# The transposed ternary weights leave the score banks by ScalarE

### What does this kernel compute?

```python
q = (x @ Wq.T).reshape(b, t, N_HEADS, HEAD_DIM)
kv_latent = x @ Wkv_down.T
k = (kv_latent @ Wk_up.T).reshape(b, t, N_HEADS, HEAD_DIM)
v = (kv_latent @ Wv_up.T).reshape(b, t, N_HEADS, HEAD_DIM)
attn = softmax(einsum('bqhd,bkhd->bhqk', q, k) * HEAD_DIM ** -0.5)
out = einsum('bhqk,bkhd->bqhd', attn, v).reshape(b, t, 2048) @ Wo.T
...
wq = clip(round(w / mean(abs(w))), -1, 1) * mean(abs(w))      # each of three 4096 x 1024
xq = clip(round(xn * s), -128, 127) / s ; s = 127 / max(abs(xn), each row)
ffn = bitlinear(silu(bitlinear(xn, w_gate)) * bitlinear(xn, w_up), w_down)
return x + attention(xn) + ffn
```

### What was edited?

The copy of the transposed weight tile moves from VectorE's program to ScalarE's. VectorE had it at the position of the transposes; ScalarE has it two positions on, behind that position's exponential. Signals and waits on it (the ring's next user of the bank, the store) follow it to ScalarE's semaphore; where the tile stands on TensorE and in the ring stays.

```diff
--- before.py
+++ after.py
@@ -308,7 +308,7 @@
                 return v_max.at(e[1])
             if e[0] == "mean":
                 return v_own.at(("bvec", e[1]))
-            if e[0] == "q":
+            if e[0] in ("q", "w"):
                 return a_misc.at(e)
             return v_misc.at(e)
 
@@ -743,18 +743,10 @@
             def shared_out(e):
                 b = slot_of(e)
                 ve.wait_ge(*p_misc.at(e))
-                if e[0] == "bias":
-                    qb, p = divmod(e[1], 4)
-                    for half in range(2):
-                        r = LR * (1 - half)
-                        i = ve.tensor_copy(qe(qb, p, half)[r:r + 1, :], bank(b)[r:r + 1, :])
-                else:
-                    j = e[1]
-                    if j >= 2:
-                        ve.wait_ge(*d_ws[j % 2].at(j - 2))
-                    elif j == 0:
-                        ve.wait_ge(*p_tr.at(("wo", 7, 1)))
-                    i = ve.tensor_copy(wts[j % 2], tbank(b))
+                qb, p = divmod(e[1], 4)
+                for half in range(2):
+                    r = LR * (1 - half)
+                    i = ve.tensor_copy(qe(qb, p, half)[r:r + 1, :], bank(b)[r:r + 1, :])
                 i.then_inc(*v_misc.up(e))
 
             for g in range(POS):
@@ -770,7 +762,7 @@
                 for e in misc_at.get(g, []):
                     if e[0] == "mean":
                         mean(e[1], slot_of(e))
-                    elif e[0] != "q":
+                    elif e[0] == "bias":
                         shared_out(e)
 
 
@@ -950,6 +942,15 @@
                     if e[0] == "q":
                         ac.wait_ge(*p_misc.at(e))
                         queries_out(e[1], slot_of(e)).then_inc(*a_misc.up(e))
+                for e in misc_at.get(g - 2, []):
+                    if e[0] == "w":
+                        j = e[1]
+                        ac.wait_ge(*p_misc.at(e))
+                        if j >= 2:
+                            ac.wait_ge(*d_ws[j % 2].at(j - 2))
+                        elif j == 0:
+                            ac.wait_ge(*p_tr.at(("wo", 7, 1)))
+                        ac.activation(wts[j % 2], tbank(slot_of(e)), AF.Copy).then_inc(*a_misc.up(e))
                 hu, r = divmod(g2 - 34, 32)
                 if r == 0 and 0 <= hu < 64:
                     ac.wait_ge(*p_pv.at((hu, 31)))
@@ -1089,7 +1090,7 @@
                 gp.dma_start(out=wsb[j % 3], in_=pass_w[j][0]).then_inc(*d_wb[j % 3].up(j, 16))
 
             def w_store(j):
-                gp.wait_ge(*v_misc.at(("w", j)))
+                gp.wait_ge(*a_misc.at(("w", j)))
                 gp.dma_start(out=pass_w[j][1], in_=wts[j % 2].rearrange("pp (c t) -> pp c t", t=128)).then_inc(
                     *d_ws[j % 2].up(j, 16))
```

### What did one profiled run look like?

How to read it: one execution, slowest core, us unless ns; L and a number is a source line. 1 busy time by engine, 2 the same in 40 slices (tenths; PEclk the granted TensorE clock), 3 DMA queues, 4 the chain that set the end, 5 groups by cost and what they waited for, 6 DMA issues and landing times.

```text
span 3463.5 us, 55228 instructions; the slowest of 8 cores (3428.3 to 3463.5 us)
## 1 busy us (share of the span) xinstructions
PE 3150.1 (91%) x15854; PEld 1288.6 (37%) x15854; DVE 2054.9 (59%) x2540; ACT 1862.4 (54%) x3051; POOL 1220.0 (35%) x798
## 2 busy tenths in 40 slices
PE   2569999999999999999989799999999996899999
PEld 1423333333333333333323344444444443344444
DVE  3678778787887887787875355555555553111111
ACT  3728777777777777676768345555555543000000
POOL 4166776657767666656653000000000000011110
PEclk7769999899999999898999899999999998999999
DMA  9933333233333222222261422222222223645453
GB/s 226 268 101 86 94 92 86 73 83 99 85 86 95 55 58 54 50 50 54 54 150 22 124 55 56 55 49 44 56 55 56 56 50 101 175 132 153 136 148 116
DMA packets 376474, 314.92 MB, mean 91 GB/s; under 512 B 295232, under 2 KB 319808, under 8 KB 376192
## 3 DMA queue, kind: packets, MB, share of 16 engines
q0 software_dynamic: 55152, 176.84, 17.9%
q1 hardware_dynamic: 304400, 117.76, 15.2%
q10 hardware_dynamic: 16640, 16.78, 1.7%
HBM read 240.42 MB, written 79.82 MB: 92 GB/s over the span
## 4 chain that ended last, share of the span: by engine, by line
PE 82%; ACT 5%; DMA 4%; issue 4%; DVE 2%; SPq 1%; ACTq 1%; POOL 0%; DVEq 0%; POOLq 0%
PE psF L579 16%; PE psF L567 13%; PE psF L610 12%; PE psF L653 12%; PE psF L619 11%; PE psF L529 9%; DMA arC<-Wg 2%; ACT arB L944 2%; PE psF L592 2%; PE psF L457 2%; PE psF L643 1%; PE psF L520 1%; DVE smf L733 1%; DMA arB<-Wq 1%; ACT arB L934 1%
## 5 line engine op out<-in xcount | busy, mean ns | idle before, releaser
L733 DVE TENSOR_REDUCE smf<-psF 128x2 f32<-128x1024 f32 x1024 | 1234.3, 1222 | 306.3 <-PE psF L529 282.9
L944 ACT ACTIVATE arB<-psF 128x512 bf16<-128x512 f32 x2048 | 1139.7, 601 | 413.8 <-PE psF L567 385.9
L567 PE MATMUL psF<-arB 128*128 128x512 bf16 (+1 forms) x2048 | 810.4, 401 | 9.7 <-ACT arB L944 7.9
L579 PE MATMUL psF<-arB 128*128 128x512 bf16 x2048 | 788.6, 405 | 31.0 <-ACT arB L944 20.4
L529 PE MATMUL psF<-arB 64*128 64x512 bf16 x2048 | 426.8, 412 | 83.8 <-ACT arB L873 62.8
L619 PE MATMUL psF<-arB 128*128 128x512 bf16 x2048 | 486.0, 381 | 7.8 <-DMA arB<-wuT_d 7.5
L610 PE MATMUL psF<-arA,arB 128*128 128x512 bf16 x2048 | 488.6, 382 | 1.7 <-ACT arB L934 1.7
L653 PE MATMUL psF<-arB,arA 128*128 128x512 bf16 x2048 | 452.8, 382 | 30.7 <-DMA arB<-wdT_d 27.6
L834 DVE TENSOR_TENSOR arC<-psF,arC 128x512 f32<-128x512 f32 x256 | 176.8, 691 | 420.7 <-PE psF L619 388.5
L1007 ACT ACTIVATE arC<-psF,smf 128x512 f32<-128x512 f32 x256 | 175.5, 686 | 415.9 <-PE psF L610 414.8
L1109 POOL TENSOR_SCALAR sw<-arC,smf 128x1024 bf16<-128x1024 f32 x96 | 356.9, 3718 | 15.2 <-DVE smf L716 10.5
(11 more groups left out here) (120 smaller groups left out, 2269.2 us busy)
## 6 DMA issues: line engine op xcount, KB each, us to landing
arC<-Wg POOLq DMA_DIRECT2D x64, 512.0 KB, 6.4
arC<-Wu POOLq DMA_DIRECT2D x64, 512.0 KB, 5.1
arC<-Wd POOLq DMA_DIRECT2D x64, 512.0 KB, 5.3
hqT_d<-p1b SPq DMA_DIRECT2D x32, 1024.0 KB, 8.5
arA<-hqT_d SPq DMA_DIRECT2D x32, 1024.0 KB, 7.4
arC<-x SPq DMA_DIRECT2D x32, 512.0 KB, 9.1
arC<-x POOLq DMA_DIRECT2D x32, 512.0 KB, 7.2
y<-arC POOLq DMA_DIRECT2D x32, 512.0 KB, 6.8
```

What stands on the lines that cost most here:

```text
L567: pe.matmul(bank(4 + g2 % 3), latE[half][0:rows, kt * 128:(kt + 1) * 128], qe(qb, p, half)[0:rows, :], start=True, stop=True).then_inc(*p_ ...
L579: pe.matmul(bank(7), latV[hu % 2][:, kt, :], pT[(32 * hu + kt) % 8], start=(kt == 0), stop=(kt == 31)).then_inc(*p_pv.up((hu, kt)))
L733: ve.tensor_reduce(mx[n % 2].rearrange("pp (x c) -> pp c x", c=8)[:, c, j * 2: j * 2 + 2], bank(slot_of(("p1", k1)), 2).rearrange("pp (h k ...
L944: ac.activation(pT[g2 % 8], bank(4 + g2 % 3), AF.Exp).then_inc(*a_exp.up(g2))
```

### How long did it take before?

| | us |
|---|---|
| times of three runs | 3461.57, 3700.03, 3751.24 |
| median | 3700.03 |
| profiled execution, its own time | 3465.06 |
| its span (slowest core) | 3463.5 |
| TensorE busy | 3150.1 (91%) |
| VectorE busy | 2054.9 (59%) |
| ScalarE busy | 1862.4 (54%) |
| GpSimd busy | 1220.0 (35%) |

### Faster or slower?

Run time went up by 4.1%.

| | before | after |
|---|---|---|
| times, us | 3461.57, 3465.55, 3700.03, 3751.24 | 3600.22, 3826.89, 3829.61, 3923.51 |
| span of the profiled execution, us | 3463.5 | 3598.7 |
| median span of the cores of each die, us | 3452.0, 3444.5 | 3588.1, 3582.5 |
| TensorE busy, us | 3150.1 (91%) | 3170.6 (88%) |
| VectorE busy, us | 2054.9 (59%) | 1994.1 (55%) |

The changed kernel is slower: 1.0409 times the kernel before, with a 95% interval of 1.0343 to 1.0474, which is about 142 us on 3465 us. A fifth execution of the changed kernel took 3609.91 us and is in the ratio too. The times above 3650 us, two of the four before and three of the four after, are executions in which a die's granted TensorE clock was lower, whatever the kernel, and the ratio leaves them out; the profiled executions are not of them.

The account below looks back on a forecast made before the run. It took TensorE as the attention's limit, only just. Waits of 1.5 us at 92 copies made 138 us; with a quarter back, about +100 us on 3465 us gave 3565 us, 8 times in 10 between 3490 and 3635 us.

Parts of the forecast that it names:

- the wait that carries it: Attention: TensorE waits for the copy's bank at the score pair three positions on, 1.5 us for each of 92 copies, 138 us.
- the waits behind the query copies: Attention: ScalarE takes query copies out of a score bank three positions late; TensorE waited 28 times 2.1 us, 58.3 us.
- 0.4 us off: Attention, each copy's wait: 1.9 us less 0.4 us, for standing one position earlier with two more matmuls on TensorE meanwhile.
- A quarter I expect back, since VectorE and ScalarE catch up during the stall: Attention: a quarter of the 138 us of waits is recovered, leaving about +100 us.
- ScalarE's 98 us of work: Attention: 96 copies at 1016 ns each give ScalarE about 98 us more work, which now lies on the path.
- The strongest case against me: Attention: VectorE is the hidden pacer, busy over 80%; copies fit ScalarE's idle time, 66 us come off in part, 3430 us.

### Why was the prediction right in kind and too small in one term?

The main cause of the outcome: ScalarE makes the copy two positions behind the transposes, behind two further exponentials in its queue, so the score bank comes free only after the pair of first scores that needs it is due. TensorE, the limiting engine of the attention, stood still at all 96 copies, 133.5 us in all, and the kernel became about 142 us slower (1.0409, 1.0343 to 1.0474). With the same ScalarE copies two positions earlier these waits were 2.9 us and the ratio 1.0041; with the copies back on VectorE but as late, it was 1.0240. So the place in the queue decides most of the loss. What the change of engine adds depends on the place: 0.4% at the early one, 1.7% (1.0240 to 1.0409) at the late one.

- **The direction, and the wait that carries it, were right.** I forecast slower, with TensorE waiting at the pair three positions on, as it does behind the query copies. The trace shows that wait, and hardly another that grew: waits on exponentials fell from 28.3 to 20.0 us. In ScalarE's queue a copy whose input is ready for 2 us still waits for the exponentials ahead of it. The Trainium skill, "PSUM — Partial Sum Buffer", section "Engine vs sequencer instructions", says that the queues of ScalarE and VectorE are strictly first in, first out; by that rule, the trace agrees (transposes done at 924.55 us, copy at 926.49 us).
- **The size of one wait was nearly right.** I worked 1.5 us out of the waits behind the query copies, with 0.4 us off because the new copy stands one position earlier, and measured 1.39 us. Some of that is luck: moving the ScalarE copy one position further up took 0.83 us off each wait (1.39 to 0.56 us), not 0.4, so another part of the sum was too small. I counted 92, leaving out four that stand ahead of the first exponentials; those four waited too, 96 in all. The product hardly differs: 138 us forecast, 133.5 us measured.
- **What failed is the term behind it: "A quarter I expect back, since VectorE and ScalarE catch up during the stall".** I took 35 us off the 138 and forecast +100 us, 3565 us. On balance nothing came back. Catching up gains only where TensorE had been waiting, and there was little of that to shorten: in the attention its idle time grew by 122 us against 133.5 us of waits on the copy, so 12 us came back, 8 of them at the exponentials. But TensorE was also busy 23 us longer for the same work (1585.18 and 1608.20 us, at a granted clock of 0.92 and 0.91), which was not in the sum. Whether that belongs to the change is open, as cores of the same profiled execution differ as much (0.91 to 0.93). VectorE's room is worth nothing: a kernel with no copy on any engine took 1.0015 times the kernel before (0.9985 to 1.0045). VectorE used the stall to stand still: its idle time ahead of the maxima grew from 306.3 to 515.6 us over the run. With the term at zero the forecast would have been 3603 us; the profiled execution took 3600.22 us, inside my range of 3490 to 3635 us. The median of the four times, 3828.25 us, lies far outside it; the range had no room for such times, though two of the three times of before that I had were 3700.03 and 3751.24 us.
- **I priced ScalarE's 98 us of work only through the bank, and that left a cost out of sight.** With an idle copy of that shape on ScalarE at the changed kernel's place, and no bank held, the kernel took 1.0168 times the time before (1.0123 to 1.0213), 58 us, through exponentials that come late: 88.2 us of waits on them in place of 28.3. With VectorE's copy late and ScalarE untouched the kernel lost 83 us. The two prices add up to 141 us and the changed kernel lost 142, but that is no sign that they add. On the six cores with nearly all TensorE records, its mean idle time from 206 us to the first feed-forward copy grew by 54 us with the load alone (121.5 to 175.9), by 102 us with the late VectorE copy (to 223.7), and by 121 us with both in one (to 242.1), less than the 157 us of the sum; and TensorE's busy time was 23 us shorter than before with the late VectorE copy (1578.5 and 1555.7 us), which hides part of its cost. In the changed kernel's trace the waits on exponentials don't grow, so late exponentials seem to fall inside the waits for the bank; that is my reading. What is shown is that each alone costs less than both.
- **The strongest case against me fell.** It was that VectorE paces the attention unseen, being busy over 80% of the stretch from 300 to 1850 us, and that the time comes down to 3430 us. VectorE was busy for just under 80% of it (1238 of 1550 us), it waits for TensorE's pairs, and without the copies nothing got faster. The Trainium skill, "Perfetto Trace Analysis", section "Optimizing Scalar/DVE Operations", says that moving work from VectorE to ScalarE may make sense where VectorE is saturated. This trace had no such case: TensorE waited 12.4 us for maxima in the whole attention of the kernel before.

### What carries over to other kernels?

When a copy out of a shared PSUM bank moves to another engine, price the moment at which the bank comes free, not the busy time: find the next user of the bank, count what stands between in the new engine's queue, and compare it with what TensorE has to do meanwhile. If the engine must be changed, put the copy as early in the new queue as its input allows; here two places in the program were worth 3.7% of the time with ScalarE (1.0041 to 1.0409) and 2.4% with VectorE, and the change of engine at the early place 0.4%. Relief for an engine that the bottleneck didn't wait for gained nothing here, so don't book it, and don't book a recovery either unless the trace shows waits that it could shorten.

### What did the runs show of the hardware?

For 128x1024 bf16 out of the score banks ScalarE took 1019 ns and VectorE 692 ns, so the move makes each copy 0.33 us longer as well. ScalarE's copy of that shape from SBUF took 1048 ns. TensorE stood still for some 120 us more, and its granted clock hardly differed: in the attention it was 0.92 before (206 to 1960 us) and 0.91 after (206 to 2104 us), and 1.00 in the feed-forward part of both. I had not expected that 1 us of work without any dependence, on an engine that is busy 72% of the attention of the kernel before (1265.69 of 1754 us), costs 0.6 us each time (58 us / 96) at one place and 0.23 us (22 us / 96) two positions earlier.
